# Where the loads of a second part stand in a DMA queue, and who splits the first keys

## The chip, the core and the metric

One core of one Trainium2 chip runs the whole program. Its engines are TensorE (PE in the rows; its weight loads are PEld), VectorE (DVE), ScalarE (ACT), GpSimd (POOL) and SyncE (SP), which only issues DMAs. The metric is the device time of one execution in microseconds; lower is better.

## The reference, cut to what matters

The kernel computes a cross attention and then a mixing block (a recurrence over 256 positions with a gated feed-forward) on its output. Only the attention is touched by the change, and of the mixing block only its loads.

```python
q = hidden_state @ Wq + bq                    # 4 batches, 256 rows, 32 heads of 8
k = encoder_hidden_state @ Wk + bk            # 1601 keys, 8 heads of 8
v = encoder_hidden_state @ Wv + bv
scores = einsum('bkgld,bksd->bkgls', q, k) * scale + encoder_attention_mask
attn = softmax(scores, axis=-1)
out = einsum('bkgls,bksd->bkgld', attn, v)    # then Wo, a norm, and the mixing block
```

## The kernel before, in words

**Units.** Each of 4 batches is cut into 4 units of 8 query heads. A unit has 52 maximum steps: TensorE multiplies queries with a bank of 512 keys (L649), VectorE takes the maximum of each row (L866, L868). The 52 maxima are joined (L876), split into three bf16 terms by GpSimd (L490, L493), turned by TensorE (L666), copied by ScalarE (L816), and put as extra rows beside the queries in `q_t` by two DMAs that SP issues (`place_maxima`, L416 to L421). Only then can TensorE make the unit's scores (L681), 13 key tiles of 4 pieces; ScalarE takes the exponential of each (L805) and TensorE multiplies them with the values (L701). Scores of one unit run while the maxima of the next are taken: the first score stands in TensorE's order behind 14 maximum steps of the next unit. Every engine walks one fixed list (`STEADY`, or the same list with small lags), written out by `order()`.

**The first batch.** Ahead of that, all engines walk the list `FIRST`. TensorE turns x and the context (rounds `xT` and `ctxT`), multiplies them with the weights (`q`, and `kv` in four rounds: three of 512 keys and one of 65), and ScalarE moves each round out of PSUM with its bias. Queries and keys are then split into three bf16 terms each: copy, subtract, copy, subtract, copy, five dependent instructions per round (L852 and L854 on VectorE, L529 and L531 on GpSimd). VectorE splits the queries and the first two key rounds, GpSimd the last two. Both count up one semaphore, `k_split`, and GpSimd first waits until VectorE's ten steps are on it (L526, L527). From the split terms SP places 12 pieces of queries (L390) and, once all 20 key steps are counted, 48 pieces of keys (L392), 12 for each unit, six for each half of the rows. Each half of each unit has a semaphore for which TensorE waits.

**Masks.** The four masks are loaded early (L425), two of them into memory that is used otherwise later (`probs`, `w_nat`). VectorE takes the absolute maximum of five half masks (L905) and ScalarE sums three (L831); a count of the non-zero results gives a flag, for which TensorE waits before it branches into a masked or an unmasked form of `STEADY`. In this run the masks are zero. VectorE's order before: memset of `k_t`, query split, two mask maxima, two key rounds, three mask maxima, the flag.

**The query bias.** ScalarE loads `bq` as a row; GpSimd reorders it (L478); ScalarE then issues two DMAs that turn the row into columns `bq_col` (L760), waits, and scales them (L762). All of ScalarE's first moves out of PSUM stand behind that.

**SP's list.** Weights, first context, four masks, query pieces, key pieces, the second context (`load_context(1)`), then the 34 loads of the mixing part (`load_second_part`, L218), then `STEADY`: the first unit's maxima, the eight weights that are turned later (`load_turned`, L224), and so on.

Of the kernel before, what the change touches and what calls it, by code (L numbers as in the profile page):

```python
# [12 lines left out]
P = 128  # L13
# [7 lines left out]
CT = C // P  # L21
# [31 lines left out]
DVE_ROUNDS = 2  # L53
# [19 lines left out]
def order():  # L73
# [53 lines left out]
    for n in range(PREP_AT["vT", 0]):  # L127
        first.append(("prep", 0, 0, n))
        what, i = PREP[n]
        if what in ("q", "kv"):  # L130
            first += [("split", 0, 0, (what, 5 * i + k)) for k in range(5)]
        if what == "q":
            first += [("place", 0, 0, ("q", *divmod(k, TERMS))) for k in range(2 * TERMS)]
            first += [("mask_max", 0, *part) for part in DVE_MASKS[0:2]]
        if what == "kv" and i == DVE_ROUNDS - 1:
            first += [("mask_max", 0, *part) for part in DVE_MASKS[2:]]
# [12 lines left out]
FIRST_POOL = [item for item in FIRST if item[0] == "split" and item[3][0] == "kv" and item[3][1] >= 5 * DVE_ROUNDS]  # L149
# [99 lines left out]
def attention(nc, sem, held, loads_in, a):  # L249
# [3 lines left out]
    with ExitStack() as here:  # L253
# [80 lines left out]
        bias_turned = sem("bias_turned")  # L334
        bias_scaled = sem("bias_scaled")
# [5 lines left out]
        k_split = sem("k_split")  # L341
        operands_in = [sem(f"operands_in{n}") for n in range(2)]
# [30 lines left out]
        with nc.Block() as block:  # L373

            def place(eng, b, u, what, half, term):
# [4 lines left out]
                else:  # L380
                    eng.wait_ge(k_clear, 1)
                    if u == 0:
                        eng.wait_ge(k_split, 5 * KV_ROUNDS * (b + 1))
# [14 lines left out]
            def _(sp):  # L398
# [32 lines left out]
                load_second_part(sp, held, loads_in, a)  # L431
                for kind, b, u, n in STEADY:
# [9 lines left out]
                    elif kind == "load_turned":  # L442
                        sp.wait_ge(mask_summed, len(ACT_MASKS))
                        load_turned(sp, held, loads_in, a)
# [10 lines left out]
            def _(pool):  # L455
# [51 lines left out]
                def split(batch, what, step):  # L507
# [5 lines left out]
                    else:  # L513
                        lo, hi = BANK * i, min(BANK * (i + 1), S)
                        full, part, done, at = kv_t[0:SPLIT, lo:hi], k_part[:, k, lo:hi], k_split, 5 * (KV_ROUNDS * batch + i)
                    if step:
                        pool.wait_ge(done, at + step)
                    else:
# [7 lines left out]
                        if batch == 0 and i == DVE_ROUNDS:  # L526
                            pool.wait_ge(k_split, 5 * DVE_ROUNDS)  # L527
# [41 lines left out]
            def _(pe):  # L569
                pe.wait_ge(const_ready, 1)  # L570
                pe.wait_ge(weights_in, 48)
                pe.wait_ge(wq_ready, 6)

# [116 lines left out]
                def values(batch, u, t):  # L690
# [3 lines left out]
                    if t == 0:  # L694
# [3 lines left out]
                        if batch or u:  # L698
                            pe.wait_ge(pv_copied, UNITS * batch + u)
                    for j in range(4):  # L700
# [50 lines left out]
            def _(act):  # L751
# [6 lines left out]
                act.wait_ge(bias_turned, 2)  # L758
                for half in range(2):
                    act.dma_start(bq_col[:, half:half + 1], bq_p[:, half * P:(half + 1) * P], allow_slow_non_contiguous=True).then_inc(bias_in, 16)  # L760
                act.wait_ge(bias_in, 48)
                act.activation(bq_col[:], bq_col[:], ACT.Copy, scale=SCALE).then_inc(bias_scaled, 1)  # L762
# [816 lines left out]
```

## Time and profile before

| | us |
|---|---|
| median of 3 runs | 899.1 (897.4 to 899.62) |
| profiled execution: its time | 899.1 |
| its span, first to last instruction | 897.4 |
| TensorE busy | 750.8 |
| VectorE busy | 710.0 |
| ScalarE busy | 528.9 |
| GpSimd busy | 184.9 |

The span is what the trace shows; the time is what the run measured, and is longer by what lies around the first and last instruction. Busy shares are means over stages: the start up to about 100 us, the attention up to about 650 us, the mixing part behind it. Idle time of an engine costs something only where that engine, or what it holds up, sets the pace of its stage.

### The profile page before, as it was taken

How to read it: one execution, taken by the hardware profiler on the slowest of the kernel's cores; microseconds unless marked ns; L12 is line 12 of the kernel's file. 1: busy time of each engine (PE TensorE's matmuls, PEld its weight loads, DVE VectorE, ACT ScalarE, POOL GpSimd, SP SyncE). 2: the span in 40 equal slices, each digit the busy share in tenths (PEclk: the TensorE clock that was granted, in tenths of full speed). 3: DMA queues.
4: the chain of work that ended last, by engine and by line, in shares of the span. 5: the costliest groups of instructions: out<-in, count | busy, mean ns of one | idle time of the engine just before them, and what ended most of it. 6: DMA issues, size and time to landing. Idle time of an engine off the chain costs nothing. (4 is left out here: it accounts for less than half of the span.)

```text
span 897.4 us, 13143 instructions
## 1 busy us (share of the span) xinstructions
PE 750.8 (84%) x4751; PEld 311.2 (35%) x4751; DVE 710.0 (79%) x1251; ACT 528.9 (59%) x1033; POOL 184.9 (21%) x272
## 2 busy tenths in 40 slices
PE   2487699889899988999998898988768988966878
PEld 1221133222232222232322222222155666755666
DVE  4789577999977999987899999991056769858766
ACT  1400577888877888888788888888821221110132
POOL 3210044100024200024210000007023424443200
PEclk9855699999999999999999999999977999977999
DMA  8516302122202032011130000000000000000001
GB/s 303 130 39 197 97 1 36 23 35 86 76 1 37 2 56 87 20 56 26 12 44 14 1 3 1 1 2 2 1 1 0 1 1 0 1 1 0 1 0 48
DMA packets 26908, 32.33 MB, mean 36 GB/s; under 512 B 4301, under 2 KB 23770, under 8 KB 26842
## 3 DMA queue, kind: packets, MB, share of 16 engines
q1 hardware_dynamic: 26392, 31.47, 13.9%
q8 instruction: 39, 0.64, 0.3%
q14 instruction: 27, 0.22, 0.1%
q10 hardware_dynamic: 450, 0.00, 0.0%
HBM read 22.15 MB, written 1.05 MB: 26 GB/s over the span
## 5 line engine op out<-in xcount | busy, mean ns | idle before, releaser
L866 DVE TENSOR_REDUCE max_part<-p_ring 128x1 f32<-128x512 f32 x768 | 469.5, 683 | 45.5 <-PE p_ring L649 41.7
L805 ACT ACTIVATE probs<-p_sc 128x512 f32<-128x512 f32 (+1 forms) x832 | 434.9, 601 | 80.1 <-PE p_sc L681 79.1
L681 PE MATMUL p_sc<-q_t,k_t 51*128 51x512 bf16 (+1 forms) x832 | 250.6, 386 | 64.1 <-ACT probs L805 53.5
L649 PE MATMUL p_ring<-k_t,q_t 48*128 48x512 bf16 (+1 forms) x1024 | 265.3, 351 | 7.6 <-DMA k_t<-k_part 6.2
L701 PE MATMUL p_pv<-probs,v_aug 128*32 128x512 f32 (+1 forms) x1664 | 222.5, 607 | 0.1
L681 PEld LDWEIGHTS p_sc<-q_t,k_t 51*128 51x128 bf16 (+1 forms) x832 | 64.7, 95 | 347.1 <-ACT probs L805 283.0
L649 PEld LDWEIGHTS p_ring<-k_t,q_t 48*128 48x128 bf16 x1024 | 70.3, 95 | 39.7 <-DVE max_part L866 24.4
L490 POOL TENSOR_TENSOR max_split<-neg_max,zeros 128x16 bf16<-128x16 f32 x16 | 3.5, 220 | 281.2 <-DVE neg_max L876 281.2
L701 PEld LDWEIGHTS p_pv<-probs,v_aug 128*32 128x32 f32 (+1 forms) x1664 | 32.8, 108 | 47.7 <-issue 42.0
L1501 DVE TENSOR_TENSOR_SCAN states<-w_all,states,kv_in 128x256 f32<-128x256 f32 x64 | 48.6, 831 | 0.3
L886 DVE RECIPROCAL row_sum<-p_ring 128x16 f32<-128x16 f32 x16 | 4.1, 258 | 52.9 <-PE p_ring L712 52.9
L1143 PE MATMUL bank<-mixed,w_t 128*128 128x256 f32 x128 | 34.7, 420 | 7.4 <-issue 7.4
L1085 POOL TENSOR_TENSOR mixed<-mixed,xa_t 128x512 f32<-128x512 f32 x20 | 25.6, 1296 | 71.4 <-DVE mixed L1466 71.4
L1099 POOL TENSOR_TENSOR read<-states,r_all 128x2048 f32<-128x2048 f32 x8 | 33.5, 4183 | 17.6 <-DVE states L1501 17.6
L529 POOL CAST k_part<-kv_t 64x512 bf16<-64x512 f32 (+1 forms) x42 | 20.9, 499 | 66.8 <-ACT kv_t L788 36.1
L1231 PE MATMUL bank<-read,ctx_nat 128*128 128x256 f32 x128 | 30.9, 397 | 2.1 <-DVE mixed L1466 2.1
L1134 PE MATMUL bank<-w_t,k_all 128*128 128x256 f32 x64 | 20.1, 473 | 14.1 <-DVE k_all L1526 14.1
L1143 PEld LDWEIGHTS bank<-mixed,w_t 128*128 128x128 f32 x128 | 25.6, 209 | 15.9 <-issue 12.5
L1222 PE MATMUL bank<-v_all,ctx_nat 128*128 128x256 f32 x128 | 30.3, 392 | 0.0
L502 POOL TENSOR_TENSOR v_aug<-v_f,zeros 128x208 f32<-128x208 f32 x16 | 9.8, 620 | 95.1 <-PE p_pv L701 82.4
L868 DVE TENSOR_REDUCE max_part<-p_ring 128x4 f32<-128x260 f32 x64 | 24.5, 423 | 5.5 <-PE p_ring L649 5.5
L1360 ACT ACTIVATE k_all<-k_all,cols 128x256 f32<-128x256 f32 x8 | 4.4, 592 | 41.6 <-DVE k_all L1524 41.6
(165 smaller groups left out, 713.4 us busy)
## 6 DMA issues: line engine op xcount, KB each, us to landing
mask<-in_mask_Bx1xSxS_ff_dram SPq DMA_DIRECT2D x4, 1601.0 KB, 9.3
ctx_nat<-in_ctx_dram SPq DMA_DIRECT2D x12, 512.0 KB, 6.3
k_t<-k_part SPq DMA_DIRECT2D x36, 100.1 KB
q_t<-q_part SPq DMA_DIRECT2D x48, 64.0 KB
probs<-in_mask_Bx1xSxS_ff_dram SPq DMA_DIRECT2D x1, 1601.0 KB, 18.0
w_nat<-in_mask_Bx1xSxS_ff_dram SPq DMA_DIRECT2D x1, 1601.0 KB, 20.9
k_t<-k_part SPq DMA_DIRECT2D x48, 25.0 KB
x_bat<-in_x_dram SPq DMA_DIRECT2D x4, 256.0 KB, 2.9
```

What stands on the lines that cost most here:

```text
L649: mm = pe.matmul(out[:, at:at + s1 - s0], q_t[rows, batch % 2, u, h, lt * P:(lt + 1) * P], k_t[rows, batch % 2, u, s0:s1], start=True, sto ...
L681: mm = pe.matmul(out, k_t[rows, batch % 2, u, t * P:t * P + r], q_t[rows, batch % 2, u, heads, :], start=True, stop=not masked)
L701: mm = pe.matmul(p_pv[32 * j:32 * j + 32, :], v_aug[0:r, t, 2 * u + j // 2, :], probs[0:r, t_buf(u, t), j, :], start=(t == 0), stop=(t == ...
L805: act.activation(probs[0:r, t_buf(u, t), score_tile(j), :], p_sc[0:r, e % SCORE_BUFFERS, :], ACT.Exp).then_inc(exp_done, 1)
L866: ins = dve.tensor_reduce(max_part[:, lt, half, hh, k:k + 1], sc, AX.X, ALU.max)
L868: ins = dve.tensor_reduce(max_part[:, lt, half, :, FULL_CHUNKS], sc[:, 0:GROUPS * SHORT].rearrange("p (h s) -> p h s", h=GROUPS), AX.X, AL ...
L1085: pool.tensor_tensor(x_f, x_f, xa_t[:, :, b, 1:], ALU.add).then_inc(mixed_ready[f], 1)
L1099: pool.tensor_tensor(read[n % 2][:], states[n % 2][:, :, 0:L], r_all[:, j, b, :].unsqueeze(1).to_broadcast([P, HD, L]), ALU.mult).then_inc ...
L1143: mm = pe.matmul(halves(out)[:, jo, :], weight[:, j, jo * P:(jo + 1) * P], source[:, j, b, :], start=(j == 0), stop=(j == CT - 1))
L1222: mm = pe.matmul(out[:, t * L:(t + 1) * L], spread[:, 2 * i + t].rearrange("p h s -> p (h s)"), v_all[:, j, b, :], start=True, stop=True)
L1231: mm = pe.matmul(out[:, 0:L], gather[:, t].rearrange("p h s -> p (h s)"), read[n % 2][:, t, :], start=(t == 0), stop=(t == HD - 1))
L1501: ins = dve.tensor_tensor_scan(states[n % 2][:, t, 1:], w_all[:, j, b, :], kv_in[:, t, :], states[n % 2][:, t, 0:1], ALU.mult, ALU.add)
```

## The change

Three edits. First, `load_second_part` leaves its place behind `load_context(1)` and is called where the turned weights are loaded, behind the first unit's `place_maxima`; SP waits there for VectorE's five mask maxima as well. Second, `bq_col` is not made by two DMAs: TensorE waits for GpSimd's reordered row and multiplies each half of it with a single one into a column of `p_pv`, from which ScalarE scales it; the first product of values waits until that is done. Third, VectorE splits key rounds 0, 1 and 3 and GpSimd only round 2; each has its own semaphore (`k_split_first`, `k_split`), so GpSimd waits for its round alone, and whoever needs all keys waits for both. The mask maxima move in VectorE's order: two ahead of the query split, one behind it, one behind key round 0, one behind round 1 and ahead of round 3.

```diff
--- before.py
+++ after.py
@@ -50,7 +50,7 @@
 CTX_USED = PREP_AT["ctxT", CTX_ROUNDS - 1] + 1
 PLACED = 2 * 2 * TERMS * 16
 PIECE = TERMS * 16
-DVE_ROUNDS = 2
+DVE_ROUNDS = (0, 1, 3)
 DVE_MASKS = ((0, 0), (0, 1), (1, 0), (1, 1), (3, 1))
 ACT_MASKS = ((2, 0), (2, 1), (3, 0))
 
@@ -127,13 +127,17 @@
     for n in range(PREP_AT["vT", 0]):
         first.append(("prep", 0, 0, n))
         what, i = PREP[n]
+        if what == "q":
+            first += [("mask_max", 0, *part) for part in DVE_MASKS[0:2]]
         if what in ("q", "kv"):
             first += [("split", 0, 0, (what, 5 * i + k)) for k in range(5)]
         if what == "q":
             first += [("place", 0, 0, ("q", *divmod(k, TERMS))) for k in range(2 * TERMS)]
-            first += [("mask_max", 0, *part) for part in DVE_MASKS[0:2]]
-        if what == "kv" and i == DVE_ROUNDS - 1:
-            first += [("mask_max", 0, *part) for part in DVE_MASKS[2:]]
+            first.append(("mask_max", 0, *DVE_MASKS[2]))
+        if (what, i) == ("kv", 0):
+            first.append(("mask_max", 0, *DVE_MASKS[3]))
+        if (what, i) == ("kv", 2):
+            first.append(("mask_max", 0, *DVE_MASKS[4]))
     first += [("mask_sum", 0, *part) for part in ACT_MASKS]
     first += [("place", 0, u, ("k", *divmod(k, TERMS))) for u in range(UNITS) for k in range(2 * TERMS)]
     first += [(name, 0, 0, 0) for name in ("mask_any", "mask_count", "mask_flag")]
@@ -146,7 +150,7 @@
 
 
 FIRST, STEADY, STEADY_ACT, STEADY_DVE = order()
-FIRST_POOL = [item for item in FIRST if item[0] == "split" and item[3][0] == "kv" and item[3][1] >= 5 * DVE_ROUNDS]
+FIRST_POOL = [item for item in FIRST if item[0] == "split" and item[3][0] == "kv" and item[3][1] // 5 not in DVE_ROUNDS]
 FIRST_DVE = [item for item in FIRST if item not in FIRST_POOL]
 STEADY_POOL = [item for item in STEADY if item[0] in ("split_max", "v_copy", "split")]
 USERS = [item for item in FIRST + STEADY if item[0] in ("prep", "max", "turn", "normal", "mask_count")]
@@ -332,6 +336,7 @@
         const_ready = sem("const_ready")
         bias_in = sem("bias_in")
         bias_turned = sem("bias_turned")
+        bias_in_rows = sem("bias_in_rows")
         bias_scaled = sem("bias_scaled")
         prep_full = sem("prep_full")
         prep_done = sem("prep_done")
@@ -339,6 +344,11 @@
         wq_ready = sem("wq_ready")
         q_split = sem("q_split")
         k_split = sem("k_split")
+        k_split_first = sem("k_split_first")
+
+        def pool_splits(batch):
+
+            return 5 * (KV_ROUNDS * (batch + 1) - len(DVE_ROUNDS))
         operands_in = [sem(f"operands_in{n}") for n in range(2)]
         first_keys_in = [[sem(f"first_keys_in{u}{half}") for half in range(2)] for u in range(UNITS)]
 
@@ -380,7 +390,8 @@
                 else:
                     eng.wait_ge(k_clear, 1)
                     if u == 0:
-                        eng.wait_ge(k_split, 5 * KV_ROUNDS * (b + 1))
+                        eng.wait_ge(k_split, pool_splits(b))
+                        eng.wait_ge(k_split_first, 5 * len(DVE_ROUNDS))
                 if b == 1:
                     eng.wait_ge(mask_summed, len(ACT_MASKS))
                 if b > 1:
@@ -428,7 +439,6 @@
                         place(sp, b, u, *n)
                 sp.wait_ge(prep_done, CTX_USED)
                 load_context(1)
-                load_second_part(sp, held, loads_in, a)
                 for kind, b, u, n in STEADY:
                     if kind == "turn":
                         place_maxima(b, u)
@@ -441,6 +451,8 @@
                         load_mask(b)
                     elif kind == "load_turned":
                         sp.wait_ge(mask_summed, len(ACT_MASKS))
+                        sp.wait_ge(mask_maxed, len(DVE_MASKS))
+                        load_second_part(sp, held, loads_in, a)
                         load_turned(sp, held, loads_in, a)
                 sp.wait_ge(max_placed, 32 * UNITS * B)
                 for n, into in enumerate(operands_in):
@@ -512,7 +524,7 @@
                         full, part, done, at = q_f[:], q_part[:, k], q_split, 5 * batch
                     else:
                         lo, hi = BANK * i, min(BANK * (i + 1), S)
-                        full, part, done, at = kv_t[0:SPLIT, lo:hi], k_part[:, k, lo:hi], k_split, 5 * (KV_ROUNDS * batch + i)
+                        full, part, done, at = kv_t[0:SPLIT, lo:hi], k_part[:, k, lo:hi], k_split, (pool_splits(batch - 1) + 5 * i if batch else 0)
                     if step:
                         pool.wait_ge(done, at + step)
                     else:
@@ -523,8 +535,6 @@
                             for u in range(UNITS):
                                 for half in range(2):
                                     pool.wait_ge(first_keys_in[u][half], PIECE)
-                        if batch == 0 and i == DVE_ROUNDS:
-                            pool.wait_ge(k_split, 5 * DVE_ROUNDS)
                     if step % 2 == 0:
                         pool.tensor_copy(part, full).then_inc(done, 1)
                     else:
@@ -570,6 +580,10 @@
                 pe.wait_ge(const_ready, 1)
                 pe.wait_ge(weights_in, 48)
                 pe.wait_ge(wq_ready, 6)
+                pe.wait_ge(bias_turned, 2)
+                for half in range(CT):
+                    mm = pe.matmul(p_pv[:, half:half + 1], bq_p[:, half * P:(half + 1) * P], ones_col[0:1, :], start=True, stop=True)
+                mm.then_inc(bias_in_rows, 1)
 
                 def next_slot(*item):
 
@@ -697,6 +711,8 @@
                         pe.wait_ge(v_copied, UNITS * batch + u + 1)
                         if batch or u:
                             pe.wait_ge(pv_copied, UNITS * batch + u)
+                        else:
+                            pe.wait_ge(bias_scaled, 1)
                     for j in range(4):
                         mm = pe.matmul(p_pv[32 * j:32 * j + 32, :], v_aug[0:r, t, 2 * u + j // 2, :], probs[0:r, t_buf(u, t), j, :],
                                        start=(t == 0), stop=(t == ST - 1), tile_position=(0, 32 * j))
@@ -755,11 +771,8 @@
                                   allow_slow_non_contiguous=True).then_inc(bkv_in, 16)
                 act.dma_start(bkv_col[SPLIT:P, :], bv.rearrange("(n one) -> n one", one=1)).then_inc(bkv_in, 16)
                 act.wait_ge(bkv_in, 48)
-                act.wait_ge(bias_turned, 2)
-                for half in range(2):
-                    act.dma_start(bq_col[:, half:half + 1], bq_p[:, half * P:(half + 1) * P], allow_slow_non_contiguous=True).then_inc(bias_in, 16)
-                act.wait_ge(bias_in, 48)
-                act.activation(bq_col[:], bq_col[:], ACT.Copy, scale=SCALE).then_inc(bias_scaled, 1)
+                act.wait_ge(bias_in_rows, 1)
+                act.activation(bq_col[:], p_pv[:, 0:CT], ACT.Copy, scale=SCALE).then_inc(bias_scaled, 1)
                 act.wait_ge(bias_scaled, 1)
 
                 def prep(batch, n):
@@ -783,7 +796,8 @@
                     elif what == "kv":
                         if batch:
 
-                            act.wait_ge(k_split, 5 * KV_ROUNDS * batch)
+                            act.wait_ge(k_split, pool_splits(batch - 1))
+                            act.wait_ge(k_split_first, 5 * len(DVE_ROUNDS))
                         lo, hi = BANK * i, min(BANK * (i + 1), S)
                         ins = act.activation(kv_t[:, lo:hi], src[:, 0:hi - lo], ACT.Identity, bias=bkv_col[:])
                     else:
@@ -843,7 +857,7 @@
                         full, part, done, at = q_f[:], q_part[:, k], q_split, 0
                     else:
                         lo, hi = BANK * i, min(BANK * (i + 1), S)
-                        full, part, done, at = kv_t[0:SPLIT, lo:hi], k_part[:, k, lo:hi], k_split, 5 * i
+                        full, part, done, at = kv_t[0:SPLIT, lo:hi], k_part[:, k, lo:hi], k_split_first, 5 * DVE_ROUNDS.index(i)
                     if step:
                         dve.wait_ge(done, at + step)
                     else:
```

## Rows read from the trace of the kernel before

**Rows 1.** Windows: span; busy us (instructions) of PE, PEld, DVE, ACT, POOL; clock; DMA.
```profile
48.40:86.00 37.60, 36.21 (x93) 8.48 (x93) 36.95 (x65) 1.46 (x4) 3.45 (x9) 0.50 0.34 110
...
104.00:120.00 16.00, 14.80 (x107) 5.17 (x108) 12.09 (x21) 13.13 (x27) 4.13 (x5) 1.00 0.01 2
```
**Rows 2.** Order of time, 78 to 97: start, duration, engine, line, work [idle before].
```profile
78.14 0.38 SPq L218 DMA_DIRECT2D x_nat<-in_x_dram  x1
...
83.56 0.37 ACT L816 ACTIVATE max_t<-p_ring 24x256 bf16<-24x256 bf16 x1 [28.93 <-PE p_ring L666]
...
93.35 1.62 SPq L421 DMA_DIRECT2D q_t<-max_t  x2
...
96.24 0.61 PE L681 MATMUL p_sc<-q_t,k_t 51*128 51x512 bf16 x1 [10.10 <-DMA q_t<-max_t]
```
**Rows 3.** Order of time, the start up to the first maximum.
```profile
19.02 0.20 ACT L762 ACTIVATE bq_col<-bq_col 128x2 f32<-128x2 f32 x1 [7.54 <-DMA bq_col<-bq_p]
...
24.60 0.43 DVE L852 CAST q_part<-q_f 128x512 bf16<-128x512 f32 x1 [10.33 <-ACT q_f L782]
...
27.31 3.54 DVE L905 TENSOR_REDUCE mask_sum<-mask 128x1 f32<-128x1601 f32 x2
...
30.77 0.41 DVE L852 CAST k_part<-kv_t 64x512 bf16<-64x512 f32 x1
...
33.14 0.89 ACT L788 ACTIVATE kv_t<-p_ring,bkv_col 128x512 f32<-128x512 f32 x2 [1.97 <-PE p_ring L623]
...
36.14 3.53 DVE L905 TENSOR_REDUCE mask_sum<-mask 128x1 f32<-128x1601 f32 x2
36.36 0.60 POOL L529 CAST k_part<-kv_t 64x512 bf16<-64x512 f32 x1 [28.21 <-DVE k_part L852]
...
40.10 0.79 POOL L529 CAST k_part<-kv_t 64x512 bf16<-64x512 f32 x2
...
41.43 0.17 DVE L910 TENSOR_SCALAR mask_any<-mask_sum 128x8 f32<-128x8 f32 x1
...
42.23 0.15 DVE L913 TENSOR_SCALAR mask_flag<-p_ring 1x1 int32<-1x1 f32 x1 [0.63 <-PE p_ring L720]
42.33 33.15 SPq L392 DMA_DIRECT2D k_t<-k_part  x48
...
48.36 2.71 PE L649 MATMUL p_ring<-k_t,q_t 48*128 48x512 bf16 x6 [6.17 <-DMA k_t<-k_part]
```
**Rows 4.** Mask loads: two issues in order of time; three by DMA issues (us to landing).
```profile
5.64 2.18 SPq L425 DMA_DIRECT2D mask<-in_mask_Bx1xSxS_ff_dram  x2
...
9.40 0.62 SPq L425 DMA_DIRECT2D w_nat<-in_mask_Bx1xSxS_ff_dram  x1
...
mask<-in_mask_Bx1xSxS_ff_dram SPq DMA_DIRECT2D x1, 1601.0 KB, 12.3
...
mask<-in_mask_Bx1xSxS_ff_dram SPq DMA_DIRECT2D x1, 1601.0 KB, 15.1
...
w_nat<-in_mask_Bx1xSxS_ff_dram SPq DMA_DIRECT2D x1, 1601.0 KB, 20.9
```
**Rows 5.** Line 1526 (durations: shortest, median, longest, ns); two instructions in order of time.
```profile
L1526 DVE TENSOR_TENSOR k_all<-k_all,g_all x4: 691/1868/3782, 822.7 to 871.9; 128x512 f32<-128x512 f32 x4
...
842.68 4.16 POOL L1099 TENSOR_TENSOR read<-states,r_all 128x2048 f32<-128x2048 f32 x1
...
843.60 3.78 DVE L1526 TENSOR_TENSOR k_all<-k_all,g_all 128x512 f32<-128x512 f32 x1 [1.16 <-ACT k_all L1360]
```
**Rows 6.** Order of time on SP: the second unit's maxima.
```profile
132.94 1.46 SPq L421 DMA_DIRECT2D q_t<-max_t  x2
```
**Rows 7.** Order of time on TensorE: the first three groups of value products.
```profile
100.03 1.93 PE L701 MATMUL p_pv<-probs,v_aug 128*32 128x512 f32 x8
...
104.17 1.06 PE L701 MATMUL p_pv<-probs,v_aug 128*32 128x512 f32 x8
107.15 1.06 PE L701 MATMUL p_pv<-probs,v_aug 128*32 128x512 f32 x8
```

## The prediction

> **What bounds the kernel now.** I read the views in this order: the windows by stage, to find where an engine that ought to set the pace stands still; the list of waits, for what it stands still; the order of time around that wait; and the order of time of the first 50 us. From the first scores on, the order of the work on each engine is fixed and no edit touches it, so I take that part as a block that slides. What can change lies ahead of it, and it is one chain with two weak places.
>
> The larger one is a wait of TensorE: 10.1 us before the first score, for the DMA that puts the first unit's maxima beside the queries. The reader is to see in the order of time why that DMA is late. ScalarE has the turned maxima ready at 83.56 + 0.37 = 83.93, but SP issues their DMA only at 93.35, since from 78.14 on it issues the 34 loads of the mixing part, 15.2 us. The first score starts 96.24 - 93.35 = 2.89 us after that issue begins [rows 2]. So 9.4 us of the chain are SP's queue. The second weak place is the start. SP begins to place keys at 42.33, right after GpSimd's last split; GpSimd had idled 28.21 us before its first one at 36.36, though ScalarE had delivered both of its rounds of keys by 33.14 + 0.89 = 34.03: it waits, on one semaphore, for VectorE's two rounds. The first maximum follows at 48.36 [rows 3]. Between these two places VectorE and TensorE work without a break: 36.95 and 36.21 us of the 37.6 from 48.4 to 86 [rows 1].
>
> **The change: the loads behind the maxima.** All 34 loads go behind the first unit's two DMAs of maxima. SP then has nothing to issue between the second context's loads and the maxima. These are issued at about 83.93 + 0.1, and the first score follows 2.9 us later, at 86.9 in place of 96.24: **-9.3 us**. TensorE's work ahead of the first score ends at 96.24 - 10.10 = 86.14 [rows 2], so it isn't the limit, with 0.8 us to spare. The wait comes back elsewhere if SP is now late for the next unit: behind the first maxima (1.62) it issues 15.2 us of moved loads and the eight weight loads, at 15.2 / 34 = 0.45 each some 3.6, together 20.4 us, where the next unit's maxima come 132.94 - 93.35 = 39.6 us after the first one's [rows 2, 6]. That is hidden, with some 19 us of cover; nothing before the mixing part uses what is loaded. SP's added wait for VectorE's mask maxima is met before 41.43, where the test of all of them starts [rows 3]; behind it stand only these loads, the weights and what follows.
>
> **The bias through TensorE.** Two DMAs go, for which ScalarE idled 7.54 us, and two one-column matmuls come, with a wait of TensorE for GpSimd's reordered row. I cost both at nothing. What covers them is VectorE's new wait for the mask (next part): the queries would be ready near 24.60 - 7.5 = 17.1, and VectorE wants them at 21.4 [rows 3], so 4.3 us are to spare; without that cover they would cost their own time. The whole preparation moves up by about 7.5 us, GpSimd's round of keys to near 34.0 - 7.5 = 26.5. It doesn't bring 7.5 us, because VectorE, the next in the chain, is given masks first.
>
> **The splits.** VectorE now starts with two mask maxima and waits for batch 0's mask; the query splits and all else stand behind it, and SP's placing of queries and keys waits for those. That mask lands 12.3 us after 5.64, at 17.9 [rows 4]. From there, in the new order: two mask maxima 30.77 - 27.31 = 3.46; the query split 27.31 - 24.60 = 2.71; then maximum and key round in turn, a round being (36.14 - 30.77) / 2 = 2.69 and a maximum 1.73, three maxima and two long rounds in all; last the short round of 65 keys [rows 3]. No row shows that one on VectorE: its five pieces take no less than 0.15 each (VectorE's smallest row), and at most GpSimd's 42.33 - 40.70 = 1.6, from the middle of the casts at 40.10 on [rows 3]; I take 1.0, nearer to VectorE's own row. Sum: 17.9 + 3.46 + 2.71 + 3 x 1.73 + 2 x 2.69 + 1.0 = 35.7. Masks 1 and 3 land by 7.8 + 15.1 = 22.9 and 9.40 + 20.9 = 30.3 [rows 4], wanted at 24.1 and 33.0. So the placing would start at 35.8, 6.5 us sooner.
>
> But two engines now split at the same time, and here the trace speaks against the change. VectorE's product of two SBUF tensors takes 0.69 us at its shortest and 3.78 us when it starts at 843.60 beside a GpSimd product that runs from 842.68 to 846.84: it waits 3.24 for the other's end and then takes its own time [rows 5]. In the old order GpSimd split only beside VectorE's mask maxima (36.14 on), which were not slowed: 3.53 for two there, 3.54 at 27.31 [rows 3]. In the new one GpSimd's round becomes ready near 26.5, when VectorE is in its first key round (25.8 to 28.5 if alone). If both alternate piece by piece, VectorE's round grows by the GpSimd pieces that fall between: nothing if these splits don't exclude each other, at most GpSimd's whole round of 40.7 - 36.36 = 4.3 us [rows 3]. I take 3.2, nearer to the upper end, since the row that I have is one of full exclusion, less a piece that has begun before VectorE wants to or comes after its last. That puts the placing at 39.0, -3.3.
>
> The Trainium skill has a rule for it (SBUF — State Buffer, section SBUF: two separate sides): a VectorE instruction with two SBUF inputs, or in a two-port mode, and a GpSimd instruction hold a shared pair of ports exclusively, and the other one blocks for the whole of it. The row of 3.78 us agrees. With every piece exclusive for all of its time the placing would start at 35.8 + 4.3 = 40.1, with none at 35.8.
>
> Behind the placing, the first maximum comes 48.36 - 42.33 = 6.03 us later if the keys' DMAs set it. But TensorE also waits for the mask flag and then branches: 0.95 us from the test at 41.43 to the flag's end at 42.38, and 5.98 from there to 48.36 [rows 3]. The trace can't say which came last. By the keys the first maximum comes at 45.1, by the flag at 39.0 + 0.95 + 5.98 = 45.9; I take 45.4: **-3.0 us**, between -6.5 (no exclusion, keys) and -1.3 (full exclusion, flag: 35.8 + 4.3 + 6.93 = 47.0).
>
> **The sum.** -9.3 - 3.0 = -12.3. The profiled execution has a span of 897.4 and a time of 899.1, which is also the median of the runs, so 899.1 - 12.3 = **886.8**. I add nothing for TensorE's clock. It was granted at 0.50 of full, 1.2 GHz, from 48.4 to 86, where VectorE set the pace, and at 1.00, 2.4 GHz, from 104 on [rows 1]. Low, it costs something once scores run: from one batch of value products to the next 104.17 - 100.03 = 4.14 us, against 107.15 - 104.17 = 2.98 later [rows 7], 1.16 more. Whether it rises a step sooner or later in the new order I can't tell: 1.2 us either way.
>
> **Rivals.**
> 1. *No exclusion between the splits.* The mask maxima and GpSimd's splits didn't slow each other, so not all pairs do. Then the start gives 5.7 to 6.5, and the time is 899.1 - 9.3 - 6.2 = 883.6. Against it: the 3.78 us row, a product of two SBUF tensors as the subtractions are.
> 2. *The start gives nothing.* The mask lands later than its queue time says, or the queries' own DMAs, issued while masks are still under way, hold the first maximum. Then only the loads count: 899.1 - 9.3 = 889.8. Against it: 12.3 us to landing is a measured time, with the same DMAs ahead.
> 3. *The clock stays low, and it ends slower.* TensorE worked 36.21 of 37.6 us and stayed at 1.2 GHz; it rose after the scores had begun, and those had followed a rest of 10 us that now goes. Eleven steps of value products at 1.16 us eat the 12.3 us; from a whole unit of 13 on, the kernel is slower by more than 0.3%; two units would give 899.1 - 12.3 + 30 = 917. Against it: it rose within two steps once scores ran, and they are the same.
> 4. *The loads' wait turns up again* before the second unit's scores: it needs 19 us more of SP than I count, and gives up to 899.
>
> **Numbers.** Less than 0.3% (2.7 us) is about what a measurement of this kernel can't tell from no change. Forecast (885.3 to 888.3) 0.50; rival 1 0.24; rival 2 0.18; rival 4 or a mix that ends at 891 to 896 0.03; no change 0.03; rival 3 0.02. So faster 0.95, same 0.03, slower 0.02. The range reaches from rival 1 at its lower bound, with 1 us for the clock (899.1 - 9.3 - 6.5 - 1 = 882.3), to rival 2 with 0.7 for the clock, 890.5.
>
> **What would show it.** No wait over 1.5 us for the maxima's DMA, and SP's 34 loads behind it; VectorE's first mask maximum near 18; a subtraction of VectorE's first key round at 1.2 to 1.9 us in place of 0.69, beside GpSimd's; placing of keys from 39.0, first maximum near 45.4. The step on exclusion is wrong if VectorE's subtractions all stay at 0.7 and the placing starts before 36.5; the step on the loads if the first score comes less than 8 us nearer to the first maximum than before (47.9 us); the whole if the clock stays at 1.2 GHz beyond three steps of value products.

## The result, and the profile after

The changed kernel takes 886.89 us (median of four) against 898.9 for the kernel before: ratio 0.9863 [0.9841, 0.9884]. Some executions of several of these kernels, the one before among them, are 15 to 24 us longer at a lower granted clock (here one of 905.46 us); the ratios, and all ranges and medians from here on, leave them out, which makes it 886.38 here, 885.32 to 887.41. The profiled execution took 887.41 us with a span of 885.7. The forecast was 886.8. The total is right; the terms under it are not all right, and two of the errors cancel.

The order of time of the changed kernel's start, which answers to [rows 3] and [rows 4]: start, duration, engine, line and work, idle time before.

```profile
10.65 0.17 ACT L775 ACTIVATE bq_col<-p_pv 128x2 f32<-128x2 f32 x1
...
17.97 3.55 DVE L919 TENSOR_REDUCE mask_sum<-mask 128x1 f32<-128x1601 f32 x2 [3.70 <-DMA mask<-in_mask_Bx1xSxS_ff_dram]
...
21.44 0.42 DVE L866 CAST q_part<-q_f 128x512 bf16<-128x512 f32 x1
...
24.19 0.60 POOL L539 CAST k_part<-kv_t 64x512 bf16<-64x512 f32 x1 [16.05 <-ACT kv_t L802]
...
25.87 0.44 DVE L866 CAST k_part<-kv_t 64x512 bf16<-64x512 f32 x1
26.09 0.69 POOL L539 CAST k_part<-kv_t 64x512 bf16<-64x512 f32 x1
26.35 0.98 DVE L868 TENSOR_TENSOR kv_t<-kv_t,k_part 64x512 f32<-64x512 f32 x1
26.86 1.41 POOL L541 TENSOR_TENSOR kv_t<-kv_t,k_part 64x512 f32<-64x512 f32 x1
...
27.36 1.20 DVE L866 CAST k_part<-kv_t 64x512 bf16<-64x512 f32 x1
...
28.34 0.69 POOL L539 CAST k_part<-kv_t 64x512 bf16<-64x512 f32 x1
28.59 0.97 DVE L868 TENSOR_TENSOR kv_t<-kv_t,k_part 64x512 f32<-64x512 f32 x1
...
29.95 1.80 DVE L919 TENSOR_REDUCE mask_sum<-mask 128x1 f32<-128x1601 f32 x1
...
37.32 7.28 SPq L403 DMA_DIRECT2D k_t<-k_part  x10
...
37.93 0.15 DVE L927 TENSOR_SCALAR mask_flag<-p_ring 1x1 int32<-1x1 f32 x1 [0.63 <-PE p_ring L736]
43.30 1.01 PE L663 MATMUL p_ring<-k_t,q_t 48*128 48x512 bf16 x2 [5.42 <-DMA k_t<-k_part]
```

ScalarE has the bias at 10.65, where it had it at 19.02 [rows 3], but VectorE, which is free from 14.27 (17.97 - 3.70), waits for batch 0's mask before it does anything. GpSimd's round starts at 24.19, and its last three pieces run beside VectorE's first key round: 25.87 to 29.95, 4.08 us, where a round took 2.69 alone. Keys are placed from 37.32, and the first maximum starts at 43.30, 5.06 us sooner than at 48.36.

The same view around the first scores, which answers to [rows 2] and [rows 6].

```profile
78.49 0.37 ACT L830 ACTIVATE max_t<-p_ring 24x256 bf16<-24x256 bf16 x1 [28.92 <-PE p_ring L680]
78.89 1.61 SPq L432 DMA_DIRECT2D q_t<-max_t  x2
80.62 0.40 SPq L222 DMA_DIRECT2D x_nat<-in_x_dram  x1
...
81.75 0.60 PE L695 MATMUL p_sc<-q_t,k_t 51*128 51x512 bf16 x1 [0.69 <-DMA q_t<-max_t]
...
97.55 0.52 SPq L228 DMA_DIRECT2D w_nat<-in_L_xattn_fWv_dram  x1
118.72 1.52 SPq L432 DMA_DIRECT2D q_t<-max_t  x2
```

SP issues the maxima as soon as ScalarE has them (78.86), and TensorE waits 0.69 us in place of 10.10. From the first maximum to the first score it is 38.45 us against 47.88: 9.43 less. The moved loads and the weights are issued by 98.07, 20.65 us before SP has the second unit's maxima to issue. The first score is 14.49 us sooner than at 96.24.

But the time fell by 11.69 (899.1 to 887.41). Unit by unit, ScalarE's copy of the finished products shows where the rest went. Its last two, first of the kernel before, then of the changed one:

```profile
619.50 0.60 ACT L822 ACTIVATE pv_sb<-p_pv 128x512 f32<-128x512 f32 x1
650.11 0.60 ACT L822 ACTIVATE pv_sb<-p_pv 128x512 f32<-128x512 f32 x1 [1.19 <-PE p_pv L701]
605.56 0.60 ACT L836 ACTIVATE pv_sb<-p_pv 128x512 f32<-128x512 f32 x1
638.91 0.60 ACT L836 ACTIVATE pv_sb<-p_pv 128x512 f32<-128x512 f32 x1 [1.18 <-PE p_pv L717]
```

That of the last unit but one is 13.94 us sooner, that of the last unit 11.20. So 2.74 us go in the last unit, which takes 33.35 us and took 30.61 before. The windows of the changed kernel there, columns as in [rows 1]:

```profile
604.00:607.00 3.00, 2.22 (x13) 0.53 (x13) 0.00 (x0) 2.96 (x7) 2.93 (x2) 1.00 0.00 0
607.06:610.06 3.00, 2.85 (x12) 0.28 (x11) 0.00 (x0) 1.59 (x5) 3.00 (x4) 0.50 0.00 0
610.06:613.06 3.00, 2.89 (x13) 1.01 (x13) 0.61 (x3) 1.53 (x4) 3.00 (x3) 0.50 0.00 0
613.06:616.06 3.00, 2.53 (x16) 0.38 (x12) 0.00 (x0) 1.91 (x4) 0.14 (x1) 0.86 0.00 0
```

TensorE's granted clock falls to 0.50 of full, 1.2 GHz, for some 7 us (607.1 to 613.9). TensorE's longest pause ahead of it, 0.67 us up to 606.70, stands in e10 (below) too, up to 606.48, and there the clock stays at 1.00. ScalarE's busy time falls from 2.96 to 1.6 of 3 us meanwhile: it waits for scores.

### The profile page after: what moved, and what is told of

The parts are those of the page before. It is cut to its first block and busy times, and to the rows that moved or that the text cites. A ratio compares the mean times of both kernels' runs of the same rounds, so it can differ in the third digit from the quotient of the medians.

```text
span 885.7 us, 13161 instructions
## 1 busy us (share of the span) xinstructions
PE 751.5 (85%) x4755; PEld 310.5 (35%) x4755; DVE 712.2 (80%) x1256; ACT 529.2 (60%) x1033; POOL 184.2 (21%) x267
## 5 line engine op out<-in xcount | busy, mean ns | idle before, releaser
L1099 POOL TENSOR_TENSOR mixed<-mixed,xa_t 128x512 f32<-128x512 f32 x20 | 25.6, 1295 | 71.2 <-DVE mixed L1480 71.1
L1113 POOL TENSOR_TENSOR read<-states,r_all 128x2048 f32<-128x2048 f32 x8 | 33.5, 4185 | 17.5 <-DVE states L1515 17.5
```

Of the source, the lines that this page charges most:

```text
L1099: pool.tensor_tensor(x_f, x_f, xa_t[:, :, b, 1:], ALU.add).then_inc(mixed_ready[f], 1)
L1113: pool.tensor_tensor(read[n % 2][:], states[n % 2][:, :, 0:L], r_all[:, j, b, :].unsqueeze(1).to_broadcast([P, HD, L]), ALU.mult).then_inc ...
```

## The experiments

The theory: the loads bring 9.4 us by themselves; the bias brings most of the start; the shared splits with their new mask order bring nothing beside it, or cost, by the wait for the mask and by two engines that exclude each other. Rivals: the three edits need each other; the exclusion is no matter of the pair of engines but of these placements; the loss in the last unit belongs to the change. The table gives, for each kernel, the median of the compared executions, the ratio to the kernel before with its interval, and from its profile the start of the placing of keys, of the first maximum, and the length of the last unit (copy to copy).

| kernel | us | ratio | placing | first maximum | last unit |
|---|---|---|---|---|---|
| before | 899.1 | | 42.33 | 48.36 | 30.61 |
| whole change | 886.38 | 0.9863 [0.9841, 0.9884] | 37.32 | 43.30 | 33.35 |
| whole, e0 | 887.52 | 0.9852 [0.9824, 0.9879] | 35.73 | 41.71 | 33.24 |
| whole, e10 | 886.48 | 0.9861 [0.9824, 0.9898] | 36.85 | 42.83 | 30.61 |
| loads alone, e1 | 890.28 | 0.9896 [0.988, 0.9912] | 41.70 | 47.60 | 30.60 |
| bias alone, e2 | 891.31 | 0.991 [0.9892, 0.9928] | 33.46 | 39.40 | 30.61 |
| loads and bias, e3 | 881.54 | 0.9802 [0.9778, 0.9826] | 33.77 | 39.70 | 30.61 |
| loads and bias, e9 | 881.43 | 0.9797 [0.9766, 0.9827] | 32.79 | 38.68 | 30.60 |
| splits alone, e4 | 899.48 | 1.000 [0.9987, 1.0012] | 40.91 | 46.87 | 30.60 |
| whole, mask beside, e6 | 886.27 | 0.985 [0.9824, 0.9876] | 36.35 | 42.32 | 33.35 |
| masks last, e7 | 883.24 | 0.9811 [0.9792, 0.983] | 31.90 | 39.91 | 47.10 |
| no wait, e8 | 882.24 | 0.9815 [0.9777, 0.9852] | 31.87 | 40.73 | 30.61 |
| loads, bias, filled, e11 | 881.44 | 0.9794 [0.9764, 0.9824] | 33.34 | 39.24 | 30.60 |
| whole, filled, e12 | 885.36 | 0.9834 [0.9816, 0.9852] | 38.33 | 44.30 | 30.61 |

**The whole change again (e0).** No edit.

> The changed kernel, unchanged, profiled a second time. In the first profile TensorE's granted clock fell to 0.50 from about 607 to 613 us with no pause ahead of it, and some 2.7 us were lost there. If that is chance, the fall is gone or stands elsewhere, the keys' placing starts again near 37.3 us and the first score near 81.8, and the profiled time is near 884.7. If it belongs to the changed kernel, the clock falls again near 607 and the time is near 887.4.

The mask landed sooner (VectorE's first mask maximum at 16.35), and placing and first maximum are sooner by the same: 19.38 us from that maximum to the placing, 19.35 in the first profile. The exclusion is there again (VectorE's first key round 4.11 us), and so is the long last unit.

**The loads alone (e1).** The call leaves its place behind `load_context(1)` for the one where the turned weights are loaded.

```diff
-                load_second_part(sp, held, loads_in, a)
...
+                        sp.wait_ge(mask_maxed, len(DVE_MASKS))
+                        load_second_part(sp, held, loads_in, a)
```

> Only the 34 loads are moved. Theory (the parts add up, and the loads are worth SP's queue time): first maximum at 48.4 as before, first score at 86.8 in place of 96.24, time 9.4 less than before, 889.5. Rival (the loads, now under the first unit's scores, take something back): first score at 86.8, but the second unit's maxima or the clock later, 892 or more.

Measured 0.9896, 9.4 us of 899.8. The first term of the sum stands by itself.

**The bias alone (e2).**

```diff
+                pe.wait_ge(bias_turned, 2)
+                for half in range(CT):
+                    mm = pe.matmul(p_pv[:, half:half + 1], bq_p[:, half * P:(half + 1) * P], ones_col[0:1, :], start=True, stop=True)
+                mm.then_inc(bias_in_rows, 1)
...
-                    act.dma_start(bq_col[:, half:half + 1], bq_p[:, half * P:(half + 1) * P], allow_slow_non_contiguous=True).then_inc(bias_in, 16)
...
+                act.wait_ge(bias_in_rows, 1)
+                act.activation(bq_col[:], p_pv[:, 0:CT], ACT.Copy, scale=SCALE).then_inc(bias_scaled, 1)
```

> Only the bias goes through TensorE; order of the masks and sharing of the key splits as before. Theory (in the changed kernel the new order of masks and the shared splits lost part of what the bias had won): query split near 15.5, mask maxima from 18.2, key rounds on VectorE to 27.0, GpSimd's two rounds 27.1 to 33.1 beside mask maxima and not slowed, keys' placing from 33.2, first maximum near 39.2, that is 9 less than before and 4 less than in the changed kernel; time 889.7. Rival (the start's gain comes from sharing the splits): placing at 39 to 42, time 896 to 898.

Measured 0.991, 8.1 us, and the first maximum at 39.40, 8.96 sooner than before. Its order of time, with the splits and masks in their old order:

```profile
15.74 0.43 DVE L856 CAST q_part<-q_f 128x512 bf16<-128x512 f32 x1 [1.47 <-ACT q_f L786]
...
18.57 14.06 SPq L391 DMA_DIRECT2D q_t<-q_part  x12
...
27.27 3.53 DVE L909 TENSOR_REDUCE mask_sum<-mask 128x1 f32<-128x1601 f32 x2
27.49 0.60 POOL L530 CAST k_part<-kv_t 64x512 bf16<-64x512 f32 x1 [19.36 <-DVE k_part L856]
28.18 1.15 POOL L532 TENSOR_TENSOR kv_t<-kv_t,k_part 64x512 f32<-64x512 f32 x1
...
33.46 8.62 SPq L393 DMA_DIRECT2D k_t<-k_part  x12
33.73 0.15 DVE L917 TENSOR_SCALAR mask_flag<-p_ring 1x1 int32<-1x1 f32 x1 [0.63 <-PE p_ring L727]
```

VectorE splits the queries at 15.74, before the masks it needs have to be there, and GpSimd's pieces beside the mask maxima take 0.60, as in [rows 3], and 1.15, as there behind it (37.05 in the kernel before). Nothing stands still for long and nothing is stretched. This edit alone places keys 3.9 us sooner (33.46) than the whole change does (37.32).

**Loads and bias, without the third edit (e3).** The two diffs above together.

> The changed kernel without its third edit: loads moved, bias through TensorE, masks and splits as in the old kernel. Theory (the third edit costs about 4 us): placing from 33.2, first maximum near 39.2, first score near 77.7, time 880.5, some 4 less than the changed kernel. Rival (sharing gains): 887 or more, above the changed kernel.

Measured 0.9802: 17.8 us, the sum of the two parts (9.4 + 8.1 = 17.5) and more than the whole change gives. This version beats both kernels.

**The splits and mask order alone (e4).** The third edit of the diff, on the kernel before.

> Only the key splits are shared anew and the mask maxima reordered; the bias is turned by DMAs and the loads stand as before. Theory: queries ready at 24.6 as before, GpSimd's round near 34, now beside VectorE's round 1, whose subtractions and copies are slowed by some 1.4; placing near 40.4, first maximum near 46.4, time 897.0, within 0.3% of before. Rival (sharing is what gains): first maximum near 43.3, time 894.

Measured 1.000, where 897.0 us was expected. The first maximum is 1.5 us sooner in the profile, and nothing of it shows in the time, since the loads stand ahead of the maxima here as before:

```profile
77.36 3.48 SPq L222 DMA_DIRECT2D wo<-in_L_xattn_Wo_dram  x1
...
96.33 0.61 PE L689 MATMUL p_sc<-q_t,k_t 51*128 51x512 bf16 x1 [11.69 <-DMA q_t<-max_t]
```

The turned maxima are ready at 82.44, 1.49 sooner than before, but SP, held up by its loads (this one took 2.35 us to issue before), issues them at 93.45, and the first score starts at 96.33 as it did at 96.24. So this run shows that SP's queue hides what the splits gain at the old start; it doesn't price them behind moved loads. GpSimd and VectorE started their rounds at the same moment here (32.57 and 32.77), and VectorE's took 5.17 us, 2.5 more than alone.

**The whole change, with a mask maximum moved ahead of the first key round (e6)**, so that GpSimd would be further on when VectorE starts.

```diff
-            first.append(("mask_max", 0, *DVE_MASKS[2]))
-        if (what, i) == ("kv", 0):
-            first.append(("mask_max", 0, *DVE_MASKS[3]))
+            first += [("mask_max", 0, *part) for part in DVE_MASKS[2:4]]
```

> The changed kernel with one mask maximum moved: the fourth (batch 1, second half) stands ahead of VectorE's key round 0 and not behind it, so GpSimd's round lies beside mask maxima. Same work. If the splits exclude each other: VectorE's round 0 starts near 27.6 and overlaps GpSimd's last copy alone, its subtractions take 0.69, placing starts near 36.2 in place of 37.3, first maximum 42.2, some 1 us less time than the changed kernel. If something else made VectorE's round 4.1 us long: placing at 37.3 and no gain.

A miss: 20.15 us from the first mask maximum to the placing, within the 19.35 to 20.35 of the whole change's profiles (first, e0, e10, e12), and not 1 less. That keys are placed at 36.35, near the 36.2 expected, is luck: the mask landed at 16.20, 1.8 sooner than in the first profile. So VectorE reached its first key round at 25.82, while GpSimd had started at 24.95: all of GpSimd's later pieces still met it. Two casts of VectorE's took 1.25 and 1.20 in place of 0.42, two subtractions 0.98.

**Loads and bias, all five mask maxima behind the key rounds (e7).** GpSimd's rounds wait for nothing of VectorE's. The edit is against the changed kernel.

```diff
-DVE_ROUNDS = (0, 1, 3)
+DVE_ROUNDS = (0, 1)
...
+        if (what, i) == ("kv", 1):
+            first += [("mask_max", 0, *part) for part in DVE_MASKS]
...
```

> The changed kernel with VectorE's queue turned round: query split, key rounds 0 and 1, and only then all five mask maxima; GpSimd splits rounds 2 and 3 on its own semaphore without waiting for VectorE. Theory: VectorE's rounds end near 23.6, GpSimd's rounds run 24.1 to 30.1 beside mask maxima and are not slowed; placing from 30.2. The flag then comes last: mask maxima to 32.3, ScalarE's sums to 32.8, flag at 33.8. By the keys the first maximum would come at 36.2; by the flag no later than 33.8 + 5.2 = 39.0. Time 879 to 882, 4 to 7 less than the changed kernel. Rival (queries' pieces wait behind the mask loads in the DMA queues): first maximum not before 39 or later although both are early.

Order of time of its start (its last unit comes under "What stays open"):

```profile
31.90 9.41 SPq L398 DMA_DIRECT2D k_t<-k_part  x13
32.86 1.82 DVE L914 TENSOR_REDUCE mask_sum<-w_nat 128x1 f32<-128x1601 f32 x1 [0.53 <-DMA w_nat<-in_mask_Bx1xSxS_ff_dram]
...
35.52 0.15 DVE L922 TENSOR_SCALAR mask_flag<-p_ring 1x1 int32<-1x1 f32 x1 [0.63 <-PE p_ring L731]
39.91 1.44 PE L658 MATMUL p_ring<-k_t,q_t 48*128 48x512 bf16 x3 [4.43 <-DMA k_t<-k_part]
```

Keys are placed earlier than anywhere before, but now the fourth mask, landing at 32.86, sets the flag at 35.67, and the first maximum follows 4.24 us behind the flag, not 5.9 to 6.0 behind the placing. It is no sooner than in e3 or e9. The wait that the page names (the keys' DMA) had long been over; the flag came last.

**Loads and bias, GpSimd's wait for VectorE taken away (e8).** Its two rounds of the first batch have a semaphore of their own. Of the edit against e3, the wait that goes:

```diff
...
-                        if batch == 0 and i == DVE_ROUNDS:
-                            pool.wait_ge(k_split, 5 * DVE_ROUNDS)
...
```

> The kernel with the moved loads and the turned bias but without the third edit, and in it one wait taken away: GpSimd's two rounds of the first batch's key split no longer wait for VectorE's two. If VectorE and GpSimd get into each other's way in short pieces, as the third edit's runs showed (a round that takes VectorE 2.69 us alone took 4.1 to 5.2 us beside GpSimd's), GpSimd starts near 24.4 us beside VectorE's second round, that round ends near 29.6 instead of 27.3, the mask maxima near 34.8, the flag near 35.7 instead of 33.8, and the first maximum starts at 39.9 to 40.9 instead of 39.7, though the keys are placed near 31: about 881.7 us, no gain. If they do not, the flag stays at 33.8, the keys are placed 2 to 3 us earlier, and the first maximum starts near 38.0: about 879.8 us.

Order of time of its start:

```profile
25.59 1.20 POOL L537 TENSOR_TENSOR kv_t<-kv_t,k_part 64x512 f32<-64x512 f32 x1
25.82 1.52 DVE L864 TENSOR_TENSOR kv_t<-kv_t,k_part 64x512 f32<-64x512 f32 x1
...
27.89 1.15 POOL L537 TENSOR_TENSOR kv_t<-kv_t,k_part 64x512 f32<-64x512 f32 x1
28.13 1.45 DVE L864 TENSOR_TENSOR kv_t<-kv_t,k_part 64x512 f32<-64x512 f32 x1
...
31.87 10.09 SPq L399 DMA_DIRECT2D k_t<-k_part  x14
...
36.35 0.14 DVE L923 TENSOR_SCALAR mask_flag<-p_ring 1x1 int32<-1x1 f32 x1 [0.63 <-PE p_ring L732]
40.73 1.86 PE L659 MATMUL p_ring<-k_t,q_t 48*128 48x512 bf16 x4 [4.42 <-issue]
```

VectorE's second round takes 24.61 to 30.26, 5.65 us for 2.69. Its subtraction that starts at 25.82 ends at 27.34, 0.55 after GpSimd's product (25.59 + 1.20 = 26.79): it waits for nearly all of it. The masks, pushed back, set the flag at 36.49; the first maximum is at 40.73, within the range given for exclusion, 4.24 us behind the flag. Keys are ready sooner and it brings nothing: 882.2 to 885.3 us, against 880.17 to 882.85 for e9 on the same chip. The two differ in that wait and its semaphores alone, so the stretched round is shown to come from the two engines' work side by side. The wait that made GpSimd idle 28 us in [rows 3] kept them apart, and was not the weak place that the forecast took it for.

**With and without the third edit on one chip (e9, e10).**

> The kernel with the moved loads and the turned bias and without the third edit, run once more on the same chip as the whole change. If the third edit costs what the two starts differ by (first maximum 39.7 against 43.3 and 41.7) and the clock's fall in the last unit belongs to it too (2.7 us), this one takes about 882 us and its last unit 30.6 us, and the whole change 4 to 6 us more. If the fall in the last unit comes by chance, it may turn up here as well, and the two differ by the start alone, 2 to 3.6 us.

> The changed kernel once more, on the same chip as the one without its third edit. Placing 19.4 us after the first mask maximum starts, as in its two profiles so far, and the first maximum near 42 to 43; 886 to 888 us. If the fall of TensorE's granted clock in the last unit belongs to this kernel, that unit takes 33.3 us again; if it comes by chance, 30.6 us is as likely.

The order of time of e9:

```profile
15.05 0.43 DVE L857 CAST q_part<-q_f 128x512 bf16<-128x512 f32 x1 [0.78 <-ACT q_f L787]
...
26.80 0.61 POOL L531 CAST k_part<-kv_t 64x512 bf16<-64x512 f32 x1 [18.65 <-DVE k_part L857]
...
32.79 7.18 SPq L393 DMA_DIRECT2D k_t<-k_part  x10
38.68 1.86 PE L655 MATMUL p_ring<-k_t,q_t 48*128 48x512 bf16 x4 [5.36 <-DMA k_t<-k_part]
```

and of e10:

```profile
16.62 3.55 DVE L919 TENSOR_REDUCE mask_sum<-mask 128x1 f32<-128x1601 f32 x2 [2.35 <-DMA mask<-in_mask_Bx1xSxS_ff_dram]
...
25.03 1.52 DVE L868 TENSOR_TENSOR kv_t<-kv_t,k_part 64x512 f32<-64x512 f32 x1
...
36.85 7.28 SPq L403 DMA_DIRECT2D k_t<-k_part  x10
42.83 1.44 PE L663 MATMUL p_ring<-k_t,q_t 48*128 48x512 bf16 x3 [5.42 <-DMA k_t<-k_part]
```

The first maxima differ by 4.15 us and the profiled times by 4.16 (880.17 and 884.33): all of it arises in the start. Working it out: VectorE begins 1.57 us later (16.62 against 15.05), since it waits for the mask; from there to the placing it is 20.23 against 17.74, 2.49 more. In e9 that path holds two mask maxima and GpSimd's two rounds, 26.80 to 32.69, with three maxima hidden beside them; in e10 it holds five maxima, the short round on VectorE, and 2.3 us by which the first key round is stretched (24.52 to 29.48). The compared executions don't overlap: 880.17 to 882.85 and 884.33 to 889.31, with medians 5.05 apart; the 0.9 beyond the profiles' difference isn't assigned. Nor do the starts: with the bias edit and without the third (e2, e3, e9, e11) the first maximum is at 38.68 to 39.70, in the whole change (first, e0, e10, e12) at 41.71 to 44.30, later where the mask landed later.

The 19.4 us that e10 was expected to take from the mask maximum to the placing were missed by 0.8: GpSimd and VectorE began together (24.11 and 24.52), and the key round is stretched by 2.3 in place of 1.4. Its last unit takes 30.61 us, so the fall of the clock in it does not come with every execution of this kernel.

**Two products more in the last unit (e11 on loads and bias, e12 on the whole change).** Their results aren't read by anybody.

```diff
+                    if batch == B - 1 and u == UNITS - 1 and j == 3:
+                        if t == 0:
+                            pe.wait_ge(max_done, A_PER_UNIT * UNITS * B)
+                        for _ in range(2):
+                            pe.matmul(p_ring[:, SPARE, :], ident_b[:], k_t[:, batch % 2, u, 0:BANK], start=True, stop=True)
```

> The kernel without the third edit, with two extra 512-column products whose results nobody reads ahead of every fourth score of the last unit, where TensorE has the least to do. If the clock falls in that unit because TensorE has too little to do there, it stays at 1.00 through it in every profile; the unit takes 30.6 us and the time is that of the kernel without the third edit, about 882 us. If the extra work is on the path that sets the end, each pair costs up to 0.4 us and the unit is up to 3 us longer. If the fall has another cause, the clock can be 0.50 in some of its last unit all the same.

> The whole changed kernel with the same two extra products, whose results nobody reads, ahead of every fourth score of the last unit. In three of the four profiles of the whole change that unit took 33.2 to 33.4 us at a granted clock that fell to 0.50 in it, and in the fourth 30.6. If TensorE's having too little to do there is the cause, the clock stays at 1.00, the unit takes 30.6 us and the median is 2 to 3 us below the whole change's 887, at 884 to 885. If it is not, the unit takes 33 us in most executions again and the median stays at 886 to 888; one profile alone can tell this only if the clock falls in it.

In both the unit takes 30.6 us at a clock of 1.00, so the extra products cost nothing there. e11 tells no more, since e3 and e9 had no long last unit either. e12's median of 885.36 lies between the two expectations, and one profile without a fall is what e10 gave without the products. Inconclusive.

## Why the forecast came out right

**The loads: right, in mechanism and size.** Forecast -9.3, measured -9.43 in the profile and -9.4 alone. Behind the maxima the queue has the cover that was named: 20.65 us, forecast some 19. Rival 4 falls.

**The start: right in mechanism, mis-sized, -5.06 for -3.0.** Four of its terms came out as worked: mask at 17.97 (17.9; by luck, since VectorE's first mask maximum starts anywhere from 16.20 to 17.98 in the six profiles with this order of masks), masks and queries 3.47 and 2.70, key round 1 at 2.68, and the short round at 1.13 (1.0). Two terms were too large. The *exclusion*, 3.2, measured 1.4 in this profile: the queries' side moved up by 8.4 to 9.7 us and not by 7.5, so that GpSimd's round was ready at 24.19 in place of 26.5, and its first two pieces were over, or all but over, when VectorE wanted to start. Where both begin together it is nearer to what was forecast: 2.3 in e10, 2.5 in e4, 3.0 in e8; and the subtractions named as a sign, 1.2 to 1.9 us, are 0.98 in this profile and 1.51 to 1.52 at their longest in e0, e4, e8 and e10. The rest was the *first maximum behind the placing*, taken as 6.4 between two candidates: it came 5.98 behind the placing, and 5.22 behind the flag's end (38.08); e7 and e8, in which the flag was the limit, show 4.24 from there, so it wasn't here. Rival 2 (no gain in the start) falls by the 5.06, rival 1 (no exclusion) by the durations: subtractions stretch to 0.98 and up to 1.52, and casts to 1.25. The Trainium skill (SBUF — State Buffer, section SBUF: two separate sides) says that the one who comes second is blocked for the whole of the other's instruction; e8's subtraction, which ends 0.55 us after GpSimd's product and takes 0.68 alone, agrees but for 0.13. So do the mask maxima in e2, which aren't stretched: the same page, section Who interferes with whom, counts reductions among what never contends.

**The bias, "cost at nothing", hidden behind the mask: right in the whole change, and the step that misled.** Queries were ready and VectorE idled 3.70 us for the mask. But the price of that cover was not named: without the new mask order the bias brings the first maximum 8.96 us forward (e2), more than the whole change does. What the start gains comes from the bias edit; the third edit takes 4.15 of it back (e9, e10). The reading of GpSimd's 28 us of idle time as a weak place failed: it was idle time that cost nothing as long as three mask maxima ran beside its rounds; e8, without it, gained nothing.

**The clock: +2.74 against "nothing".** At the first scores it rose as it did before (value products 4.06 and then 2.98 us apart, [rows 7] 4.14 and 2.98), and rival 3 falls. But it fell once more in the last unit, in the stretch that the forecast took "as a block that slides"; there that step failed. That loss of 2.74 and the 2.06 that the start gave beyond the forecast nearly cancel, which is why 886.8 was hit. That is luck: e10's profile, with a start 5.53 sooner than before and no fall, is at 884.33. The terms: -9.43 - 5.06 + 2.74 + 0.06 for the rest = -11.69.

**What stays open.** Why the clock falls in the last unit. It did in three profiles with the third edit (first, e0, and e6 with one mask moved), not in three others with it (e4, e10, and e12 with the filled unit), and in none of those of before, e1, e2, e3, e8, e9 and e11. It also did in e7's profile, an execution of 902.16 us; a stretch of its windows, and the copy that ends the unit:

```profile
605.00:620.00 15.00, 13.95 (x52) 2.22 (x44) 0.61 (x3) 7.44 (x16) 5.21 (x5) 0.50 0.00 0
649.65 0.60 ACT L831 ACTIVATE pv_sb<-p_pv 128x512 f32<-128x512 f32 x1 [2.87 <-PE p_pv L712]
```

There it fell at 603.3, in the same place of the unit, but stayed low to 657.9, and the unit took 47.10 us. Since e7 shares the key splits as the kernel before does, the new sharing is no condition of the fall; with the changed order of masks no run shows a link. In all four the fall comes some 519 us after the rise at the first scores; in the other ten the clock holds longer, past the end of the unit. The last unit's instructions are the same in all of them, apart from the two filled ones.

## What to carry to other kernels

Two edits that shorten the same chain are to be costed against the chain that the other leaves: here the bias edit alone was worth 8 to 9 us, and the splits, which looked like a gain beside the old chain, cost 4 beside the new one. Before idle time of a second engine is used, look at what runs on the first at that time: work that the two can do side by side (maxima beside splits) is better than halves of the same work that they must do in turn. Work that waits for a late transfer goes behind work whose operands are there, as far as its own result isn't the next limit.

## What was not expected of the hardware

- TensorE's granted clock fell to 0.50 in the last unit in four of fourteen profiles, with no pause of TensorE over 0.67 us ahead of it (2.22 us busy of 3 in the stretch before, at 1.00). In three it rose after some 7 us, at a cost of 2.6 to 2.7 us; in e7 it stayed low for 54.6 us.
- VectorE's casts of 64x512 are held up beside GpSimd's work as its subtractions are: 0.42 us alone, 0.72 to 1.25 beside it. Its mask maxima aren't.
- The 12 DMAs of the queries took SP 14.06 us to issue in e2, where they began at 18.57, and 8.01 in e10, where they began at 22.90; the third mask landed near 25.6 (7.47 + 18.1) and 24.5 (7.15 + 17.3). The slow issuing goes with masks still under way; that they are its cause no run isolates.
- From the flag's end to the first maximum behind the branch it is 4.24 us where the flag is the limit (e7 and e8).
